# A sequence encoder and its items' product: the product cut into pieces between the encoder's operations

### Which function is being tuned?

```
mask = (input_ids != 25000)[..., None]
seq  = (item_emb[input_ids] + pos_emb) * mask
for i in range(2):
    x = layernorm(seq, ln1)
    q = x
    # causal attention of x (queries) on seq (keys, values); a key row that sums to 0
    # is switched off, a query row that sums to 0 gives 0
    x = mha(q, seq, Wq, Wk, Wv) + q            # the residual
    x = layernorm(x, ln2)
    x = relu(x @ W1 + b1) @ W2 + b2 + x
    seq = x * mask
feat = layernorm(seq, lnf)[:, -1, :]           # 512 x 64: only the last token
return feat @ out_item_emb.T                   # 512 x 25000, 51.2 MB
```

### Which lines change?

- The items' product is cut into 100 units (`product(i, j)`), 12 or 13 of them in each of bodies 5 to 12. The bodies now run from 0 to 12. The units of bodies 5 and 6 are those of the first 128 sequences, 7 and 8 of the second, and so on.
- The final features are made for 128 sequences at a time (128x64 operations), spread over bodies n and n + 1 for n = 4, 6, 8, 10; 1/sqrt is the shift-free form of `roots` on VectorE in place of ScalarE's Sqrt and a reciprocal.
- A unit takes a turn of `dbl0`, `dbl1` or `dbl2` in `TURNS` and is evicted by one ScalarE operation of 128x1000. The output buffers are 4 of their own (`OUTS`), the item buffers 8 of their own; a chunk of items is now loaded once for every unit, 100 loads, by SyncE, which also stores.
- `front_turn` and `back_z` of a step move from its own body into the next one.
- The residual is added inside `attended` by 16 products of 64x64 in each slot.
- `back_tokens`: ScalarE copies without the mask; the key sums are multiplied by the mask (128x32), and the last query's turned weights are multiplied by it (four VectorE operations of 128x64 in `last_turned`, which was one ScalarE copy).
- The last token's softmax is scaled after the weighted sum (128x128) instead of before it (128x512).
- The first two operations of a root become one.

```diff
             def attended(i, p, slot):
...
+                            mm(home["z", p][D * s:D * s + D, col:col + D], PT[a:a + D, u, q:q + D],
+                               V[a:a + D, u, q:q + D], slot == 0 and j == 0)
+                for j in range(J):
+                    for e in range(2):
+                        for o in range(2):
...
+                            col = W * e + D * (2 * j + o)
+                            last = mm(home["z", p][D * s:D * s + D, col:col + D], xT[a:a + D, u, q:q + D],
+                                      center[a:a + D, a:a + D], False)
...
-                for e in range(2):
-                    for j in range(J):
-                        c = W * e + P * j
-                        mm(home["z", p][:, c:c + P], xT[:, 2 * p + e, P * j:P * j + P], center[:, :], False)
...
-                step(dve.tensor_scalar(y.bitcast(I32), v.bitcast(I32), 1, None, ALU.logical_shift_right))
-                step(dve.tensor_scalar(y.bitcast(I32), y.bitcast(I32), -1.0, RSQRT_MAGIC, ALU.mult, ALU.add))
+                step(dve.tensor_scalar(y.bitcast(I32), v.bitcast(I32), -0.5, RSQRT_MAGIC, ALU.mult, ALU.add))
...
+                for u in range(U):
+                    by = mask[:, n + u * T:n + u * T + T].rearrange("p (j h) -> p j h", h=2)
+                    last = dve.tensor_tensor(to[:, :, u, 0:2, :], of[:, :, u, 0:2, :],
+                                             by.unsqueeze(3).broadcast_to([P, J, 2, 2 * J]), ALU.mult)
...
+            for q in range(RING):
+                load_items(q)
+            for q in range(NT * CH):
+                b, c = by_unit[q]
+                sp.wait_ge(l_out, q + 1)
+                sp.dma_start(out[P * b:P * b + P, c * NC:c * NC + NC],
+                             ost[:, q % OUTS, :, :].rearrange("p h n -> p (h n)")).then_inc(l_st[q % OUTS], 16)
+                if q + RING < NT * CH:
+                    load_items(q + RING)
...
+            def drain(i, j):
+
+                q = unit[i, j]
+                if q >= OUTS:
+                    act.wait_ge(l_st[q % OUTS], 16 * (q // OUTS))
+                act.wait_ge(l_mm, 2 * q + 2)
+                act.activation(ost[:, q % OUTS, :, :],
+                               home["L", j][:, :].rearrange("p (h n) -> p h n", h=2)[:, :, 0:NB],
+                               ACT.Copy).then_inc(l_out, 1)
...
+            def product(i, j):
+
+                q = unit[i, j]
+                b, c = by_unit[q]
+                pe.wait_ge(f_act, b * NF_ACT + F_FEAT)
+                pe.wait_ge(l_load[q % RING], (q // RING + 1) * 16)
+                free(pe, "L", i, j)
+                for h in range(2):
+                    mm(home["L", j][:, W * h:W * h + NB], FT[D * h:D * h + D, b, :],
+                       items[D * h:D * h + D, q % RING, :]).then_inc(l_mm, 1)
```

More of the change, by code:

```diff
@@ L295, in build, with runs, place @@
         holder = {}
-        for n in range(STEPS + max(t[2] for t in TURNS)):
+        unit = {}
+        def runs(stage, p, i):
+            if stage == "L":
+                return 1 <= i <= STEPS and (p < CH // 2 or i % 2 == 1)
+            return 0 <= i < STEPS and (stage not in FINAL or i % 2 == 1)
+        for n in range(STEPS + 1 + max(t[2] for t in TURNS)):
             for stage, p, k, d in TURNS:
-                if 0 <= n - k < STEPS:
+                if runs(stage, p, n - k):
                     prior[stage, p, n - k] = holder.get(d)
                     holder[d] = stage, p, n - k
+                    if stage == "L":
+                        unit[n - k, p] = len(unit)
+        assert len(unit) == NT * CH
+        def place(i, j):
+            return (i - 1) // 2, (j if i % 2 else (CH + 1) // 2 + j)
+        by_unit = {q: place(i, j) for (i, j), q in unit.items()}
         def free(eng, stage, i, p):
@@ L682, in last_store, with final_sums @@
                 last.then_inc(c_OT, 1)
+            def final_sums(i):
+                b = i // 2
+                cols = slice(b * FC, b * FC + FC)
+                dve.wait_ge(f_pe, b * NF_PE + F_P1)
+                final(dve.tensor_scalar(fqm, side[:, P:P + FC], 0.0, None, ALU.not_equal))
+                settled()
+                final(dve.scalar_tensor_tensor(out=fza, in0=side[:, P + FC:P + 2 * FC], scalar=v1(BV1), in1=fqm,
+                                               op0=ALU.add, op1=ALU.mult))
@@ new lines, in settled, with final_root @@
+            def settled():
+                dve.wait_ge(f_dve, n_final[0])
+            def final_root():
+                settled()
+                final(dve.tensor_scalar(fy.bitcast(I32), fv.bitcast(I32), -0.5, RSQRT_MAGIC, ALU.mult, ALU.add))
+                settled()
+                for _ in range(3):
+                    final(dve.tensor_tensor(ft, fv, fy, ALU.mult))
+                    settled()
+                    final(dve.scalar_tensor_tensor(out=ft, in0=ft, scalar=-0.5, in1=fy, op0=ALU.mult, op1=ALU.mult))
+                    settled()
+                    final(dve.scalar_tensor_tensor(out=fy, in0=ft, scalar=1.5, in1=fy, op0=ALU.add, op1=ALU.mult))
+                    settled()
@@ L820, in _ @@
-            last.then_inc(f_ready, 1)
-            for c in range(CH):
-                drain_even(c, c % 2, (c // 2) * (16 * NT))
         @block.scalar
@@ L942, in body @@
                 if 0 <= n - 1 < STEPS:
+                    front_turned(n - 1, 0)
+                if 0 < n - 4 < STEPS and (n - 4) % 2:
+                    final_features(n - 4)
+                if 0 <= n - 1 < STEPS:
+                    front_turned(n - 1, 1)
+                    back_square(n - 1, 0)
+                if 1 <= n - 4 <= STEPS:
+                    drain(n - 4, 0)
+                if 0 <= n - 1 < STEPS:
+                    back_z(n - 1, 0)
+                    back_square(n - 1, 1)
@@ L1320, in _ @@
-            for c in range(CH):
-                product(c)
+                    back_hidden(n - 1, 0)
+                    back_hidden(n - 1, 1)
+                if 0 <= n < STEPS:
+                    front_sums(n, 1)
+                if 0 < n - 4 < STEPS and (n - 4) % 2:
+                    product(n - 4, 12)
+                if 0 <= n - 2 < STEPS:
+                    last_turn(n - 2)
+            for n in range(STEPS + 5):
+                body(n)
 def kernel(r_input_ids, L0_rec_item_emb, L0_rec_pos_emb, L0_rec_ln1_g, L0_rec_ln1_b, L0_rec_Wq, L0_rec_bq,
```

607 lines of the change are left out of this document (330 added, 277 removed), and 17 rows, old and new, of the table TURNS.

### What did one profiled run look like?

How to read it: one execution, slowest core, us unless ns; L and a number is a source line. 1 busy time by engine, 2 the same in 40 slices (tenths; PEclk the granted TensorE clock), 3 DMA queues, 4 the chain that set the end, 5 groups by cost and what they waited for, 6 DMA issues and landing times. The chain is left out here.

```text
span 633.6 us, 14111 instructions
## 1 busy us (share of the span) xinstructions
PE 458.8 (72%) x5728; PEld 286.3 (45%) x5728; DVE 454.7 (72%) x992; ACT 264.0 (42%) x365; POOL 283.8 (45%) x287
## 2 busy tenths in 40 slices
PE   0006886898989989979979989966544866676662
PEld 0003574575576565566565675653212332332231
DVE  2708669789999999999999999977445443443442
ACT  0003336356546555536555546543212432333332
POOL 6777777778677777777677510000000110110000
PEclk9999869889989899989999989999655988988997
DMA  6535333233233365333333420000001999999997
GB/s 114 25 27 25 26 25 27 22 27 24 22 27 26 27 26 27 28 26 25 24 27 25 85 67 2 2 2 1 1 0 46 382 404 400 389 394 395 406 402 296
DMA packets 27103, 68.49 MB, mean 108 GB/s; under 512 B 8016, under 2 KB 8656, under 8 KB 27040
## 3 DMA queue, kind: packets, MB, share of 16 engines
q0 software_dynamic: 9792, 14.81, 24.0%
q1 hardware_dynamic: 17248, 52.79, 21.4%
HBM read 16.37 MB, written 51.20 MB: 107 GB/s over the span
## 5 line engine op out<-in xcount | busy, mean ns | idle before, releaser
L359 POOL DMA_INDIRECT emb<-item_emb,idx x256 | 268.8, 1050 | 86.1 <-issue 82.9
L371 POOL DMA_DIRECT2D emb<-items_t x13 | 6.9, 537 | 167.5 <-PE dbl L1018 152.7
L766 DVE COPY KT<-dbl 128x500 f32<-128x500 f32 x25 | 17.0, 679 | 76.5 <-DMA scores_out<-HT 67.3
L1018 PE MATMUL dbl<-emb,att 64*128 64x500 f32 x208 | 51.3, 638 | 23.7 <-DVE KT L766 16.6
L1018 PE MATMUL dbl<-held,att 64*128 64x500 f32 x192 | 46.7, 626 | 21.5 <-DVE KT L766 21.5
L1023 PE MATMUL dbl<-ident,seq 128*128 128x128 f32 x128 | 21.1, 319 | 49.6 <-DVE seq L460 49.6
L994 ACT ACTIVATE KT<-dbl 128x500 f32<-128x500 f32 x25 | 14.7, 587 | 87.0 <-DMA scores_out<-HT 75.5
L1018 PEld LDWEIGHTS dbl<-emb,att 64*128 64x128 f32 x208 | 22.8, 205 | 52.1 <-issue 40.1
L1018 PEld LDWEIGHTS dbl<-held,att 64*128 64x128 f32 x192 | 20.9, 200 | 47.2 <-issue 42.0
L1023 PEld LDWEIGHTS dbl<-ident,seq 128*128 128x128 f32 x128 | 18.0, 170 | 50.1 <-issue 30.7
L454 DVE TENSOR_TENSOR seq<-emb,pos 128x1024 f32<-128x1024 f32 x16 | 19.7, 1229 | 25.7 <-DMA emb<-item_emb,idx 25.7
(11 more groups left out here) (186 smaller groups left out, 1065.5 us busy)
## 6 DMA issues: line engine op xcount, KB each, us to landing
scores_out<-KT SPq DMA_DIRECT2D x25, 500.0 KB, 5.9
scores_out<-V SPq DMA_DIRECT2D x25, 500.0 KB, 6.6
scores_out<-QT SPq DMA_DIRECT2D x25, 500.0 KB, 6.7
scores_out<-HT SPq DMA_DIRECT2D x25, 500.0 KB, 7.8
emb<-item_emb,idx POOLq DMA_INDIRECT x256
emb<-items_t POOLq DMA_DIRECT2D x13, 250.0 KB, 6.2
held<-items_t POOLq DMA_DIRECT2D x12, 250.0 KB, 6.3
zq<-tri_c SPq DMA_DIRECT2D x1, 384.0 KB, 3.3
```

The costliest lines, as they stand in the source:

```text
L359: pool.indirect_dma_start(out=emb[:, u, D * t:D * t + D], out_offset=None, in_=item_emb, in_offset=bass.IndirectOffsetOnAxis(ap=idx[:, col ...
L371: pool.dma_start(items[c % RING], items_t[c]).then_inc(i_load[c % RING], 16)
L766: dve.tensor_copy(ost[k * NT + t][:, 0:NB], banks[2 * t][:, 0:NB]).then_inc(o_even, 1)
L1018: return pe.matmul(o, l, r, start=start, stop=True, skip_group_check=True)
```

### What were the times without the change?

| what | value |
|---|---|
| median of three runs | 635.06 us |
| profiled execution, time | 635.64 us |
| profiled execution, span | 633.6 us |
| TensorE / weight loads busy | 458.8 / 286.3 us |
| VectorE / ScalarE / GpSimd busy | 454.7 / 264.0 / 283.8 us |
| HBM read / written | 16.37 / 51.20 MB |
| mean granted TensorE clock | 0.918 |

### What was expected?

VectorE set the encoder's pace; with units, TensorE becomes the bound in bodies 5 to 7. Sum: 535.5 to the last features + 46 last units + 2.5 landing + 2 around the span = 586, say 585 us; range 548 to 628.

### What happened to the run time?

Faster: a run takes 6.0% less time than it did.

The changed kernel takes 601.14 us (median of 10 runs, 592.39 to 605.68) against 637.21 us (10 runs) for the one before: a ratio of 0.940, 95% interval 0.934 to 0.946. It is faster by 6%; the forecast was 585 us, with a range of 548 to 628. The profiled execution took 601.89 us, its span 599.9.

What follows compares the result with a forecast made beforehand.

Steps and rivals of the forecast that it cites:

- VectorE's body of 45.0 us: VectorE's work per encoder body: 3.0 us gone, 1.2 new, giving 45.0; from body 4 on 49.2 and 48.1 with final features.
- The start of body 5 at 255: Early bodies, paced by gathers at 44.0 us a body, gain little, so body 5 starts at 255 us as before.
- The residual, 0.8 us a pair: Residual on TensorE: 32 products of 64x64 replace 1.98 us a pair, taking twice 0.6 us; 1.6 us less a body.
- A unit at 0.98 us on TensorE: Each unit of the items' product takes TensorE 0.98 us, so 12.5 units add 12.3 us to a body.
- Bodies of 57 us with TensorE as the bound, 280.5 us to the last features: Bodies 5 to 7: TensorE works 54.5 us, idles about half of 4.6; three bodies 171 us, bodies 8 to 10 90.
- Rival 3: TensorE has room: VectorE still sets 49 us a body and bodies 8 to 10 take 75; 546 us, chance 0.15.
- With the gathers' own share there is room: DMA engines in bodies 5 to 7: units take 23.5 of 57 us, gathers a 0.3 share, so both fit.
- Rival 1: TensorE waits out each unit's drain, 1.03 us, 75 units: 77 us more, 662; chance 0.08 in full, 0.09 by half (623).
- Rival 2: Four output buffers and more loads: 2.7 us a unit, last 25 +22 us, bodies 9 and 10 +20; 627, chance 0.12.
- Rival 4: The new order costs without any unit, 5 us in each of bodies 0 to 4: 610 us, chance 0.12.
- The last 25 units: After the last features: 42 us by bytes, 50 by the four output buffers; 46 taken, then 2 to 3 for landing.
- The signs asked for: Right: bodies 5 to 7 55 to 60 us apart, first unit near 275; wrong: drains waiting for stores inside bodies 5 to 8.

Runs made afterwards that it cites:

- a0: The changed kernel run again with nothing changed: 601.8 us.
- nounits: The changed kernel without the units: no item loads, products, drains or stores, only the 128x512 features stored: 501.8 us.
- nodma: The changed kernel with all units' products and drains, but one store at the end and only the first eight item loads, issued after the third step's embeddings were taken: 557.3 us.
- fewg: The changed kernel with the gathers of steps 0 to 3 alone; steps 4 to 7 take step 3's embeddings again; all stores and item loads stay: 575.0 us.
- noreload: The changed kernel with only the first eight item loads, their buffers serving all units; all stores stay: 572.6 us.
- late: The changed kernel with the first eight item loads issued only after the third step's embeddings were taken: 603.4 us.
- before_enc: The kernel before the change without its items' product (no item loads, products, drains or stores): 494.1 us.

### Why was the prediction right, and where only by luck?

The range and the direction held, and the mechanism that carries the gain too: 75 of 100 units disappear under bodies 5 to 10. The stretches, by kernel:

| kernel | body 5 begins | bodies 5, 6 | body 5 to last features | last 25 |
|---|---|---|---|---|
| forecast | 255 | 114 | 280.5 | 48.5 |
| after | 268.3 | 124.9 | 282.1 | 49.5 |
| `a0` | 265.0 | 132.2 | 287.9 | 49.1 |
| `nounits` | 257.0 | 99.6 | 239.6 | none |
| `nodma` | 264.8 | 105.6 | 255.4 | 33.4 |
| `fewg` | 256.8 | 106.5 | 264.1 | 49.5 |
| `noreload` | 264.9 | 117.5 | 267.7 | 39.1 |

- *VectorE's body of 45.0 us*: right in its work. In body 3 VectorE is busy 43.0 us where it was 45.5. Bodies 2 and 3 take 45.0 and 44.8 us in the kernel after, but body 3 takes up to 46.7 in the other traces with the new order; body 4 50.4 instead of 49.2.
- *The start of body 5 at 255*: missed by 13. The step "GpSimd's queue loses the 25 loads" counted the queue and not where the new loads fall: the first eight fall on the first gathers, which pace the first bodies. `late` moved the delay with them; that `fewg` had caught up by body 3 says that its size was not fixed by the loads alone.
- *The residual, 0.8 us a pair*: right. The weighted sum begins at 287.87 and the unit behind it at 290.27, 2.4 us, where the earlier trace rows have 3.2 with the last 16 products.

```profile
287.87 0.69 PE L1105 MATMUL dbl<-V,PT 64*64 64x64 f32 x32 [0.20 <-DVE seq2T L609]
288.35 0.68 PE L1105 MATMUL dbl<-center,xT 64*64 64x64 f32 x32
289.18 0.69 PE L1105 MATMUL dbl<-V,PT 64*64 64x64 f32 x32
289.69 0.65 PE L1105 MATMUL dbl<-center,xT 64*64 64x64 f32 x32
290.27 1.11 PE L1105 MATMUL dbl<-items,FT 64*128 64x500 f32 x4
291.31 0.86 PE L1105 MATMUL dbl<-V,PT 64*64 64x64 f32 x32
```

- *A unit at 0.98 us on TensorE*: nearly, 1.04 (290.27 to 291.31). The 0.06 more is of the size that the estimate for the changes of form gave, but no run takes them apart.
- *Bodies of 57 us with TensorE as the bound, 280.5 us to the last features*: the sum came out at 282.1 by two errors that cancel. Without DMA traffic the stretch is 255.4, 25 less. Of these, 8 are in bodies 5 and 6: TensorE is the bound as forecast, but busy 51.9 us a body instead of 54.5, and idle 0.9 instead of 2.5. The other 17 are behind body 7, 149.7 us instead of 166.5. Rival 3 took 39 off, with VectorE as the bound. With the traffic the stretch is 27 more than without, 19 of them in bodies 5 and 6.
- *"With the gathers' own share there is room" on the DMA engines*: this is the step that failed. I added the shares, 0.3 for the gathers and 1.88 us a unit by bytes. Even as a sum that was thin: the earlier trace rows have 0.53 in one body and 0.32 in the other, and I took the lower; with 23.5 of 57 us the higher gives 0.94. Side by side the packets of both take longer, stores land in 7.9 to 13.1 us instead of 3.4 to 3.9, drains wait for buffers, and TensorE's own instructions come late. In bodies 5 and 6 that costs 19 us (124.9 against 105.6 in `nodma`), and 27 in `a0`.
- *Rival 1*, a unit paid in series: not seen; 0.21 us a unit in `nodma`. *Rival 2* had the right engine in the wrong place: it put the four buffers' cost into the tail, where a unit took 2.0 us as forecast, and the cost is beside the gathers, and more by load than by buffers. *Rival 4*, the order itself: 2 to 3.5 us by body 5, not 25.
- *The last 25 units*: right, 49.5 against 48.5. Bytes are most of it: `noreload` took 39.1. But `nodma` still took 33.4, 1.3 us a unit by TensorE and ScalarE, so the floor without loads is near.
- *The signs asked for*: bodies 5 and 6 take 49.4 and 75.6 us, neither in the 55 to 60 of the sign of being right, and a sign of being wrong came true, drains that wait for stores inside body 6 (3.35 and 6.85 us). The first unit begins at 290.3, not near 275; TensorE at half clock shows in body 6 (0.50 between 330 and 340 us, behind its stop of 5 us), where none was expected before body 10.

What the units cost in place of the 149 us that their product took: 16 us for 75 of them on TensorE and ScalarE, 27 for the DMA traffic beside them, 11 by the start of body 5 (8 in `a0`, none in `fewg`), 49.5 for the last 25.

### What carries over to other kernels?

Work laid beside other work needs room on every resource that it uses, and DMA shares do not add: a small-packet gather and a stream of large stores slow each other beyond their bytes, so measure the landing time of each in the stretch where they meet, not in the one where they run alone. Data read again for every block (here 25 MB instead of 6) costs where the engines have no room: 10 us for the 17 loads beside the last stores, and 7 to 15 us in bodies 5 and 6. When an engine stops inside a run of equal instructions, move the instructions: if the stop keeps its count, it is the program that comes late. The DMA queue of the instructions, if the trace has it, shows the same without an experiment.

### What did the runs show of the hardware that was not expected?

- A 500 KB store that lands in 3.4 us beside item loads alone takes 7.9 to 13.1 us at the median, by the trace, when 17 GB/s of 256-byte gathers run too.
- TensorE stood up to 8.0 us for its own instructions with gathers, stores and loads running, and 0.2 to 2.4 us at such places with the gathers alone. The stop ends 1.2 to 1.7 us behind the end of a packet of 16384 bytes on the queue of the instructions.
- After the eight loads at the start, the gathers' packets take twice the engines' time long after the loads have landed, at the same 26 GB/s: 81.4% between 40 and 110 us in the kernel after, and 38 to 41% between 30 and 110 us in the one before, `late`, `nounits` and `nodma`. `before_enc`, without such loads, has 54.6% there, and `fewg`, with them, 79.6% although it lost nothing by body 5. Why it lasts is open, and so is what it costs.

The lines for this last point, the queue's share first in the kernel after, then in `late`:

```profile
q0 software_dynamic: 1739, 1.78, 81.4%
```

```profile
q0 software_dynamic: 1860, 1.91, 38.4%
```
